# Two-tensor forms for VectorE's small steps, and three early loads on ScalarE's DMA queue, in an 8-core attention and feed-forward block

## What was changed

Three loads (constants, qkv weights, curvature) move from SyncE's queue to ScalarE's, ahead of its table load. VectorE's small operations with one tensor input get forms with two tensor inputs or become reductions over an axis of one; where a bf16 part was an input of a subtraction, a reduction first copies it to float32. The rotary step and the last part of the q/k split get a place each by stage, and all places are "vector", as before. The warm-up tile moves into yn.

```diff
+    "rotary": [0, 0, 0, 0, 0, 0, 0, 0],
+    "part": [0, 0, 0, 0],
...
-            for dst, src in ((cv[:, :], curv.partition_broadcast(P)), (wq_sb[:, :], wqkv), (kc[:, :], consts[:, 0:KCW])):
-                e.dma_start(dst, src).then_inc(first_in, 16)
...
         @block.scalar
         def _(e):
+            for dst, src in ((kc[:, :], consts[:, 0:KCW]), (wq_sb[:, :], wqkv), (cv[:, :], curv.partition_broadcast(P))):
+                e.dma_start(dst, src).then_inc(first_in, 16)
             e.preload_act_table_set("natural_log_exp_and_others")
...
+            nc.vector.memset(nscale[:, 0:1], 1.0 / HD)
+            nc.vector.memset(nscale[:, 1:2], 1.0)
...
-                    nc.vector.tensor_scalar(dst(n), src(n), mv[x][:, n, 0:1], rstd[x][:, n:n + 1],
-                                            ALU.subtract, ALU.mult).then_inc(ln_out[x], 1)
+                    nc.vector.scalar_tensor_tensor(dst(n), src(n), mv[x][:, n, 0:1], rstd[x][:, n:n + 1].broadcast_to([P, C]),
+                                                   ALU.subtract, ALU.mult).then_inc(ln_out[x], 1)
...
-                    nc.vector.tensor_scalar(n4[:, :, 0, 0:N_NORM], n4[:, :, 0, 0:N_NORM], NORM_MIN2, 1.0 / HD, ALU.max, ALU.mult)
-                    nc.vector.tensor_scalar(n4[:, :, 1, 0:N_NORM], n4[:, :, 1, 0:N_NORM], NORM_MIN2, None, ALU.max)
+                    for s in range(2):
+                        heads = n4[:, :, s, 0:N_NORM]
+                        nc.vector.scalar_tensor_tensor(heads, heads, NORM_MIN2, nscale[:, s:s + 1].unsqueeze(2)
+                                                       .broadcast_to([P, HB, N_NORM]), ALU.max, ALU.mult)
...
-                    nc.vector.tensor_scalar(hm[:, c, 1], hm[:, c, 0], ARG_MIN, None, ALU.max).then_inc(hm_step, 1)
+                    nc.vector.scalar_tensor_tensor(hm[:, c, 1], hm[:, c, 0], ARG_MIN, hm[:, c, 0], ALU.max, ALU.max).then_inc(hm_step, 1)
...
-                    nc.vector.tensor_copy(parts[0], hm[:, c, 3]).then_inc(hm_part, 1)
-                    e.wait_ge(hm_part, 3 * c + 1)
-                    nc.vector.tensor_tensor(hm[:, c, 4], hm[:, c, 3], parts[0], ALU.subtract).then_inc(hm_part, 1)
-                    e.wait_ge(hm_part, 3 * c + 2)
-                    nc.vector.tensor_copy(parts[1], hm[:, c, 4]).then_inc(hm_part, 1)
-                    e.wait_ge(hm_part, 3 * c + 3)
-                    nc.vector.tensor_tensor(parts[2], hm[:, c, 4], parts[1], ALU.subtract).then_inc(hsp_ready, 1)
+                    whole, rest_h, part_h = (hm[:, c, n] for n in (3, 4, 0))
+                    same = lambda v: v.unsqueeze(3)
+                    nc.vector.tensor_reduce(parts[0], same(whole), AX.X, ALU.max).then_inc(hm_part, 1)
+                    e.wait_ge(hm_part, 5 * c + 1)
+                    nc.vector.tensor_reduce(part_h, same(parts[0]), AX.X, ALU.max).then_inc(hm_part, 1)
+                    e.wait_ge(hm_part, 5 * c + 2)
+                    nc.vector.scalar_tensor_tensor(rest_h, whole, 1.0, part_h, ALU.mult, ALU.subtract).then_inc(hm_part, 1)
...
-                    nc.vector.scalar_tensor_tensor(mres[:, h, t], mm[:, h, t], -1.0, parts[0], ALU.mult,
+                    same = lambda v: v.unsqueeze(3)
+                    e.wait_ge(m_step[i], 6 * c + 2)
+                    nc.vector.tensor_reduce(mpart[:, h, t], same(parts[0]), AX.X, ALU.max).then_inc(m_step[i], 1)
+                    e.wait_ge(m_step[i], 6 * c + 3)
+                    nc.vector.scalar_tensor_tensor(mres[:, h, t], mm[:, h, t], -1.0, mpart[:, h, t], ALU.mult,
                                                    ALU.subtract).then_inc(m_step[i], 1)
...
-                    nc.vector.tensor_reduce(parts[1], mres[:, h, t].unsqueeze(3), AX.X, ALU.max).then_inc(m_step[i], 1)
-                    e.wait_ge(m_step[i], 4 * c + 4)
-                    nc.vector.tensor_tensor(parts[2], mres[:, h, t], parts[1], ALU.subtract).then_inc(msp_ready[i], 1)
+                    nc.vector.tensor_reduce(parts[1], same(mres[:, h, t]), AX.X, ALU.max).then_inc(m_step[i], 1)
+                    e.wait_ge(m_step[i], 6 * c + 5)
+                    nc.vector.tensor_reduce(mpart[:, h, t], same(parts[1]), AX.X, ALU.max).then_inc(m_step[i], 1)
+                    e.wait_ge(m_step[i], 6 * c + 6)
+                    nc.vector.scalar_tensor_tensor(parts[2], mres[:, h, t], 1.0, mpart[:, h, t], ALU.mult,
+                                                   ALU.subtract).then_inc(msp_ready[i], 1)
```

More of the change, by code:

```diff
@@ L229 @@
 PLACES = {"rstd": ("pool", "scalar"), "square": ("pool", "vector", "scalar"), "add_root": ("pool", "vector"),
-          "distance": ("pool", "vector", "scalar"), "shift": ("pool", "vector"), "ht": ("scalar", "vector")}
+          "distance": ("pool", "vector", "scalar"), "shift": ("pool", "vector"), "ht": ("scalar", "vector"),
+          "rotary": ("vector", "pool"), "part": ("vector", "pool")}
 WHERE = {what: [PLACES[what][v] for v in where] for what, where in CHOICE.items()}
@@ L318, in build @@
         half = sb("half", [P, N_HYP])
+        nscale = sb("nscale", [P, 2])
         xadd = sb("xadd", [P, 2, N_HYP])
@@ L322, in build @@
         unused = sb("unused", [P, NSTEP * N_HYP])
-        warm = sb("warm", [P, HALF], BF16)
         mhalf = sb("mhalf", [P, HB])
@@ L352, in build @@
         mres = sb("mres", [P, N_STD, NB])
+        mpart = sb("mpart", [P, N_STD, NB])
         msp = sb("msp", [P, NB, N_STD, NPART], BF16)
@@ L366, in build @@
         yn = sb("yn", [P, NB, C])
+        warm = yn[:, :, :].rearrange("p n c -> p (n c)")[:, 0:HALF // 2].bitcast(BF16)
         spare = Rt[:, RR - 2, :, :].rearrange("p h t -> p (h t)")
@@ L432, in build @@
         rotq_ready = sem("rotq_ready")
+        raw_ready = sem("raw_ready")
+        turned = sem("turned")
         sq_ready = sem("sq_ready")
@@ L445, in build @@
         part0_ready = sem("part0_ready")
-        part1_ready = sem("part1_ready")
-        parts_ready = sem("parts_ready")
+        part1_ready = [[sem(f"part1_ready{a}_{i}") for i in range(2)] for a in range(2)]
+        parts_ready = [[sem(f"parts_ready{a}_{i}") for i in range(2)] for a in range(2)]
         m_step = [sem(f"m_step{i}") for i in range(2)]
@@ L549, in shift, with rotary, last_part, rotary_before @@
                                  ).then_inc(sub_done[place("shift", k)], 1)
+        def rotary(engine, tb, q):
+            b = tb % 2
+            K2 = HD // 2
+            c4, s4, n4 = (t[:, tb, :].unsqueeze(1).unsqueeze(3) for t in trig)
+            pairs = q.rearrange("p (s x k h) -> p s x k h", s=2, x=2, k=K2)
+            r2 = rot2[:, b, :].rearrange("p (s x k h) -> p s x k h", s=2, x=2, k=K2)
+            engine.tensor_tensor(rot1[:, b, :].rearrange("p (s k h) -> p s k h", s=4, k=K2),
+                                 q.rearrange("p (s k h) -> p s k h", s=4, k=K2),
+                                 c4.broadcast_to([P, 4, K2, H]), ALU.mult)
+            engine.tensor_tensor(r2[:, :, 0], pairs[:, :, 1], s4.broadcast_to([P, 2, K2, H]), ALU.mult)
+            return engine.tensor_tensor(r2[:, :, 1], pairs[:, :, 0], n4.broadcast_to([P, 2, K2, H]), ALU.mult)
+        def last_part(engine, u):
+            _, a, i = u
+            engine.wait_ge(part1_ready[a][i], 1)
+            engine.nop(nofuse=True)
+            engine.tensor_tensor(sp[:, a, 2, :], rest[:, a, :], sp[:, a, 1, :], ALU.subtract).then_inc(parts_ready[a][i], 1)
+        def rotary_before(tb, where):
+            return sum(place("rotary", n) == where for n in range(tb))
         def tile(k):
@@ L678, in _ @@
                     _, a, i = u
-                    held(e, parts_ready, 2 * i + a + 1)
+                    held(e, parts_ready[a][i], 1)
                     e.dma_start((q_parts, k_parts)[a][i].rearrange("m r t -> r m t"), sp[:, a, :, :]
@@ L976, in stage @@
                     e.wait_ge(v_ones, 1)
-                    e.wait_ge(rot_ready, u[1] + 1)
+                    if place("rotary", u[1]) == "vector":
+                        e.wait_ge(rot_ready, rotary_before(u[1] + 1, "vector"))
+                    else:
+                        computed(e, u)
+                        nc.scalar.activation(qk[:, u[1], :], misc(u)[:, 0:2 * QW], ACT.Identity).then_inc(raw_ready, 1)
                     nc.scalar.activation(V[:, u[1], 0:H * VW].rearrange("p (h e) -> p h e", e=VW)[:, :, 0:HD],
@@ L1003, in stage @@
                     evacuated(e, ("split", a, i))
-                    nc.scalar.activation(sp[:, a, 1, :], rest[:, a, :], ACT.Identity).then_inc(part1_ready, 1)
+                    nc.scalar.activation(sp[:, a, 1, :], rest[:, a, :], ACT.Identity).then_inc(part1_ready[a][i], 1)
                 if what == "hx":
@@ L1145, in token_stage @@
                     norm_apply(f"a{i}", 0, tok, lambda n: xn[:, HB * i + n, :])
-                if what == "qkv":
+                if what == "qkv" and place("rotary", u[1]) == "vector":
                     tb = u[1]
-                    b = tb % 2
                     computed(e, u)
```

(46 more changed lines are left out.)

## What the kernel has to compute

```python
x = x + layernorm(attn(layernorm(x)))
x = x + layernorm(ffn(layernorm(x)))
# attn: q, k, v = x @ qkv_w.T, 16 heads of 8, rotary on q and k, causal softmax of each head's scores:
#   6 heads  q.k / sqrt(8)
#   4 heads  1 / (1e-6 + sqrt(1/curv) * arccosh(max(-curv * (q.k - tq*tk), 1 + 1e-7))),
#            tq = sqrt(1/curv + |q|^2), tk = sqrt(1/curv + |k|^2)
#   6 heads  sqrt(8) * (q/|q|).(k/|k|)
# y = concat(heads) @ proj_w.T + proj_b
# ffn: relu(x @ Wq1.T + b1) @ Wq2.T + b2, weights rounded to -1, 0, 1 by their mean absolute value
```

## Baseline

| what | value |
|---|---|
| time, median of 3 | 242.72 us |
| profiled execution: its own time | 242.32 us |
| profiled execution: span of the slowest core (all: 236.9 to 240.5) | 240.5 us |
| VectorE busy | 186.6 us (78%) |
| ScalarE busy | 196.3 us (82%) |
| TensorE busy | 180.3 us (75%) |
| GpSimd busy | 149.6 us (62%) |
| chain of waits that ended last, by engine | VectorE 42%, TensorE 29%, ScalarE 13%, issue 7%, GpSimd 7%, DMA 1% |

### Its profile

One profiled execution on the slowest core, in us unless ns is written; L12 is line 12 of the kernel. 1 busy time (PEld: TensorE's weight loads), 2 busy tenths in 40 slices (PEclk: granted clock), 3 DMA queues, 4 the chain that ended last, 5 costly groups with the idle time before them and its releaser, 6 DMA issues.

```text
span 240.5 us, 3861 instructions; the slowest of 8 cores (236.9 to 240.5 us)
## 1 busy us (share of the span) xinstructions
PE 180.3 (75%) x1147; PEld 82.6 (34%) x1162; DVE 186.6 (78%) x467; ACT 196.3 (82%) x222; POOL 149.6 (62%) x130
## 2 busy tenths in 40 slices
PE   8727628598778887788778677897759779985982
PEld 3306304244333332232333214222225232742671
DVE  2589999999976678977999888889776765248825
ACT  2949848589897898998989999999887999993552
POOL 8892451998498759896351549971794269684011
PEclk9985976989988999999999955999997999998597
DMA  5850525242005100000000000000000000000101
GB/s 105 220 12 5 129 59 149 94 124 78 33 24 139 37 0 3 0 0 3 2 0 3 3 0 1 3 0 0 3 0 3 0 3 0 3 1 0 44 0 48
DMA packets 6086, 7.99 MB, mean 33 GB/s; under 512 B 810, under 2 KB 5106, under 8 KB 5778
## 3 DMA queue, kind: packets, MB, share of 16 engines
q1 hardware_dynamic: 6066, 7.73, 12.8%
HBM read 5.56 MB, written 2.10 MB: 32 GB/s over the span
## 4 chain that ended last, share of the span: by engine, by line
DVE 42%; PE 29%; ACT 13%; issue 7%; POOL 7%; DMA 1%; DVEq 0%; POOLq 0%; ACTq 0%
DVE mx L1248 12%; PE psO L751 9%; PE psS L738 5%; PE psM L800 4%; DVE Rt L1133 4%; POOL Rt L548 3%; DVE Ut L1126 3%; DVE early L1126 3%; ACT Pt L914 3%; ACT Rt L922 2%; PE psM L720 2%; DVE xn L1108 2%; PE psM L769 2%; ACT Rt L926 2%; DMA x<-x 1%
## 5 line engine op out<-in xcount | busy, mean ns | idle before, releaser
L1248 DVE TENSOR_REDUCE mx<-psM 128x1 f32<-128x512 f32 (+3 forms) x96 | 59.4, 653 | 10.5 <-PE psM L804 5.5
L914 ACT ACTIVATE Pt<-psS 128x1024 f32<-128x1024 f32 (+2 forms) x60 | 54.2, 936 | 8.7 <-PE psS L741 6.6
L800 PE MATMUL psM<-KA,QA 128*128 128x512 bf16 (+3 forms) x114 | 35.0, 348 | 16.9 <-DVE mx L1248 6.6
L504 POOL TENSOR_TENSOR Rt<-Rt,Ut 128x2048 f32<-128x2048 f32 (+1 forms) x6 | 22.9, 3814 | 26.3 <-ACT Rt L926 26.3
L738 PE MATMUL psS<-QA,KA 128*128 128x512 bf16 (+3 forms) x138 | 35.9, 339 | 3.5 <-ACT Pt L914 2.4
L548 POOL TENSOR_TENSOR Rt<-Rt,mB 128x2048 f32<-128x2048 f32 (+3 forms) x10 | 33.5, 3348 | 7.2 <-ACT Rt L949 3.4
L751 PE MATMUL psO<-Pt,V 128*32 128x512 f32 (+3 forms) x288 | 30.3, 517 | 0.9 <-ACT Pt L914 0.5
L541 POOL TENSOR_SCALAR Rt<-Rt,rcv 128x512 f32<-128x512 f32 (+3 forms) x40 | 24.6, 616 | 9.4 <-ACT Rt L930 6.7
L800 PEld LDWEIGHTS psM<-KA,QA 128*128 128x128 bf16 x120 | 10.9, 100 | 44.0 <-DVE mx L1248 20.2
L504 POOL TENSOR_TENSOR Rt<-Rt,early 128x1536 f32<-128x1536 f32 (+2 forms) x6 | 18.6, 3094 | 8.5 <-ACT Rt L926 8.5
L738 PEld LDWEIGHTS psS<-QA,KA 128*128 128x128 bf16 x144 | 13.1, 101 | 21.8 <-issue 10.8
(11 more groups left out here) (168 smaller groups left out, 357.2 us busy)
## 6 DMA issues: line engine op xcount, KB each, us to landing
QA<-q_parts SPq DMA_DIRECT2D x6, 192.0 KB
KA<-k_parts SPq DMA_DIRECT2D x6, 192.0 KB
q_parts<-sp SPq DMA_DIRECT2D x2, 384.0 KB, 3.7
k_parts<-sp SPq DMA_DIRECT2D x2, 384.0 KB, 4.2
QA<-q_parts SPq DMA_DIRECT2D x6, 96.0 KB
KA<-k_parts SPq DMA_DIRECT2D x6, 96.0 KB
x<-x SPq DMA_DIRECT2D x2, 256.0 KB, 5.1
w_sb<-w SPq DMA_DIRECT2D x2, 256.0 KB, 7.1
```

Of the source, the lines that this page charges most:

```text
L504: engine.tensor_tensor(tile(k), tile(k), Ut[k % 2][:, :, 0:span(k)[1]], ALU.add).then_inc(pass_done_by, 1)
L800: last = nc.tensor.matmul(o[:, s - s0, :], queries(s, P * tb, P), KA[:, kh, s, 0:kn], start=s == s0, stop=not diag, skip_group_check=True)
L914: nc.scalar.activation(Pt[:, n % PR, hr[0]:hr[1], 0:w], scores_of(i, hr[1] - hr[0], w), ACT.Exp).then_inc(s_free[i % 2], 1)
L1248: nc.vector.tensor_reduce(mx[:, kh, i0:i0 + ns, tb], misc(u)[:, 0:ns * kn].rearrange("p (s k) -> p s k", s=ns), AX.X, ALU.max if s0 < N_ST ...
```

## Measured

The edit cost 4.4% of the run time.

The changed kernel takes 252.88 us (median of four runs, 251.94 to 254.82) against 242.58 us (median of four) of the kernel before: a ratio of 1.0444, with a 95% interval of 1.0376 to 1.0511, or 10.3 us more. The profiled execution took 252.69 us, its cores 246.4 to 250.7 us; before it was 236.9 to 240.5.

What follows compares the result with a forecast made beforehand. The prediction saw the change acting at the start, which waits for x's first half, and on VectorE, 42% of the chain of waits. Its terms, +0.4 - 0.5 + 0.3 - 0.2 = 0.0 us, gave 242.7 us, range 240.6 to 244.6.

Steps and rivals of the forecast that it cites:

- The splits: VectorE's splits of the score maxima, four standard and two hyperbolic: about +1.0 us of VectorE, +0.3 us on the chain.
- The steps with a bf16 input: Two VectorE steps in the maxima split: from 452 and 288 ns to about 200 ns each, saving 0.34 us.
- The layer-norm applies: VectorE's applies of 335 ns: 0.05 us off each, some ten on the chain in the closing pieces, -0.5 us.
- The smaller edits: Norm powers and curvature clamp: give back about 0.2 us.
- The start: Kernel start: constants and weights moved to the second queue make x land 0.4 us later, on the chain, +0.4 us.
- The way to the other side: Single-tensor forms hold up GpSimd's long passes; removing them shortens those, end at 240.5 us; chance of over 0.5% faster 0.33.

## Afterwards

### Why the prediction was wrong

The prediction was 242.7 us (240.6 to 244.6), no change; 252.88 us was measured, 4.4% more than before. The main cause: the longer bf16 splits of the score maxima moved VectorE's small steps behind a pass of GpSimd over a large tile, for which one of them took 2.37 us instead of 0.19; TensorE idled 3.93 us and then ran at 1.2 GHz for 9 us on the longest core (about 7 to 17 us on the others). On all eight cores the stage around it grew from 18.5 to 19.2 us to 23.7 to 24.5. With the old splits put back alone the kernel took 246.18 us, 6.7 us less by the medians and 7.6 by the ratios to the kernel before; with the splits kept and only that one GpSimd pass held back until they were done, 248.98 us, and the stage was back to 19.3 to 19.7 us.

- **The splits, given +1.0 us of VectorE and +0.3 us on the chain: the step that failed.** It took each operation at its mean duration and a third of the sum as lying on the chain, and had no term for what the delayed steps would then wait for. In fact the split that feeds TensorE had 0.15 us to spare: its last step started at 65.77 us and GpSimd's 2.37 us pass at 65.92. Adding one reduction of 1.08 us to the old kernel there, with all its old forms, made it 251.47 us against 243.91 (one execution each).
- **The steps with a bf16 input were to fall from 452 and 288 ns to 200.** They measured 388 and 236. Their means were not the price of a bf16 input: the four calls of the first took 0.17 to 1.27 us in the kernel before and 0.17 to 1.04 after. In each kernel one call of 16 columns ran over 1 us; in the kernel before it took 1.27 us and ended 0.04 us after a 3.45 us pass of GpSimd. A wait in the rows was read as a price.
- **The layer-norm applies, given -0.5 us.** The group of sixteen went from 335 to 341 ns. No gain. The 280 ns that it was to approach were those of another operation, a multiplication with one input from PSUM and no per-row scalar.
- **The smaller edits, given -0.2 us.** The first pair of norm-power steps covered 0.86 us of the chain in both kernels. The clamp of the hyperbolic maxima took 1.12 us in the one-tensor form and 1.11 in the two-tensor form, at the same place: no gain either.
- **The start, given +0.4 us.** The direction was right, the size was not: the loads moved alone cost 1.4% (0.5 to 2.4%), about 3.5 us. The step that failed is that the three loads are not waited for. In the kernel before that held on seven of the eight cores (core 3 waited 1.94 us for the constants). After the move, on core 6, x came 0.2 to 1.0 us later, but the last of the three loads landed 7.0 to 8.2 us after its issue, TensorE's transposes waited 2.1 to 3.2 us for it, and in the changed kernel the next matmuls of that core ran at a granted clock of 0.50 to 0.68. The cores differ: with the loads moved alone they were from 0.9 us early to 6.1 us late at the end of the first stages, and the time is that of the latest.
- **The way to the other side was that one-tensor forms hold up GpSimd's passes.** The passes that add the root kept their mean (3,814 and 3,807 ns). The interference exists, but it was VectorE that waited.

A rule that would have warned: the Trainium skill, "SBUF — State Buffer", section "Who interferes with whom", says that a VectorE instruction with two SBUF inputs contends with a GpSimd instruction that reads SBUF, that the ports they share are an exclusive lock and issue order decides who blocks, and that tensor_reduce never contends on trn2. By that rule the two-tensor forms could not get free of GpSimd. The traces agree: 2.37 us for 16 columns beside a 2.35 us pass, and 0.18 to 0.22 us for the reductions beside the passes.

What stays open: a second loss of 1.5 us on core 6 near 155 us of the kernel before, with TensorE at the lower clock, is in the three kernels with the longer splits and not in the one with the old splits; no run isolated its mechanism. Nor did a run put back the split of the standard heads or that of the hyperbolic heads alone. Why the last load of ScalarE's queue lands so late was not isolated either; issuing the curvature first moved the wait to the qkv weights on some cores and to x on others, where x came 4.4 us later than in the kernel before, and gained nothing (249.02 us against 243.91). The Trainium skill, "DMA: Bandwidth & Descriptors", section "Issuing engines are not separate DMA queues", says that transfers from either queue interleave on the same 16 engines; no run here separates this from other causes.

### What to carry to other kernels

Before adding even 0.2 us to VectorE's small steps on the path to TensorE, look in the timeline at when GpSimd's next long pass starts: the cost is not the step but the pass behind which it may fall, and the TensorE clock after the gap. A mean far above that of its neighbours can hold a wait; look at the minimum and maximum of the group before pricing a new form. When loads move to another queue, check when the last one that a shared wait needs lands, not only when the first issue can start, and look at every core: the time is that of the slowest.

### What the runs showed of the hardware

- VectorE's tensor_tensor, scalar_tensor_tensor, tensor_scalar and the cast from float32 to bf16, all from SBUF, waited for a GpSimd tensor_tensor in flight: 1.17, 2.37, 1.12 and 2.25 us for 16 columns that otherwise take 0.17 to 0.20 us. No tensor_reduce did, of bf16 or float32: the changed kernel's small reductions beside the passes stayed at 0.18 to 0.22 us.
- After 3.93 us without matmuls TensorE's granted clock fell to 0.50 on all eight cores, on core 6 for 9 us although it was busy for 8.02 of them; after 1.20 us without, at the same place, it stayed at 1.00 on six cores and fell to 0.50 for some 3 us on two.
- A 2 KB load issued last of three on ScalarE's queue landed 6.1 to 9.9 us after its issue, over the cores of two kernels; issued first, 3.1 to 5.3 us. On SyncE's queue, issued right behind x's first half, it had taken 3.2 to 5.1 us.
